# A two-layer attention and expert kernel: ternary weights loaded last, keys before values, and the router's steps placed earlier

### What is the reference?

```python
x = x + tanh(g_xattn[0]) * attention0(layernorm(x), ctx)     # 16 heads, image keys (257) and text keys (255), two softmaxes added
x = x + tanh(g_ffn[0])   * experts(layernorm(x))             # 64 experts, 8 per token
x = x + tanh(g_xattn[1]) * attention1(layernorm(x), ctx)     # 16 heads, masked keys, gated by a sigmoid
x = x + tanh(g_ffn[1])   * ternary_ffn(layernorm(x))         # weights rounded to -1, 0, 1 by their mean magnitude
```

```python
logits = x @ gate_weight.T
top_val, top_idx = lax.top_k(softmax(logits), 8)
# an expert that is only in second choices may be mapped to a similar one
xs = x[tok]                                  # token rows, ordered by expert
gate, up = split(ragged_dot(xs, gate_up_proj))
y = ragged_dot(silu(gate) * up, down_proj)
out = zeros_like(x).at[tok].add(y * w)
```

### What does the change do?

- The router's steps on TensorE move: batch 0's transpose, logits and ranks by two or three heads, batch 1's by two. Batch 2's logits and ranks now stand before and after the last values (stages -1 and -2), and its picks on VectorE after the last head.
- Batch 0's norm is cut in nine steps, one after the maxima of a head each (`norm_step`), where it stood in one piece at head 12. Batch 2's positions come before batch 3's norm.
- Attention 1's keys of two batches are computed, then the values of the two, where values and keys alternated batch by batch; splits, counts and flags follow that order.
- SyncE: the stacks of batches 0 and 1 are loaded before the wait for the scatters (the wait for all four stores becomes one for the first two), and the ternary weights after the expert loop.

```diff
--- before.py
+++ after.py
@@ -282,8 +282,10 @@
         Q_UNIT, K_UNIT = ([UNIT.index((kind, i)) for i in range(n)] for kind, n in (("q", 2), ("k", B)))
         ROUTES = B
 
-        ROUTE_PE = {(2, 15): ("flip", 0), (3, 0): ("logits", 0), (3, 4): ("rank", 0), (3, 8): ("flip", 1), (3, 9): ("logits", 1),
-                    (3, 12): ("rank", 1), (3, 15): ("flip", 2)}
+        ROUTE_PE = {(2, 12): ("flip", 0), (2, 14): ("logits", 0), (3, 1): ("rank", 0), (3, 6): ("flip", 1), (3, 7): ("logits", 1),
+                    (3, 10): ("rank", 1), (3, 15): ("flip", 2)}
+
+        NORM_STEP = {0: 0, 1: 1, 2: 2, 3: 3, 4: 4, 7: 5, 8: 6, 9: 7, 11: 8}
         PICKS = T * TOPK // P
 
         PROJ_BANKS = (0, 1, 6, 7)
@@ -457,28 +459,23 @@
             sp.dma_start(wo[:], d["wo1"].rearrange("(c p) n -> p c n", p=P)).then_inc(ld_o, 16)
             for n in range(RING):
                 load_weights(n, n, n)
-            for b in range(B - 1):
-                if b + 2 < B:
-                    sp.wait_ge(S["mm"], b + 1)
-                    load_ctx1(b + 2)
-                store_split(b)
-            sp.wait_ge(R["passes"], 1)
-            for w in range(2):
-                sp.dma_start(w12_raw[:, w], d[f"w{w + 1}"].rearrange("(c p) n -> p c n", p=P)).then_inc(W["ld"], 16)
-            full_rows = FF // P * P
-            sp.dma_start(w3[:, 0:FC - 1, :], d["w3"][0:full_rows].rearrange("(c p) n -> p c n", p=P)).then_inc(W["ld"], 16)
-            sp.dma_start(w3[0:FF - full_rows, FC - 1, :], d["w3"][full_rows:]).then_inc(W["ld"], 16)
-            sp.wait_ge(R["scat"], 16 * PICKS)
-            for n in range(RING):
-                load_tokens(n, n)
-            store_split(B - 1)
+            store_split(0)
+            store_split(1)
+            for b in range(2, B):
+                sp.wait_ge(S["v_mm"], b - 1)
+                load_ctx1(b)
             for r in range(2):
-                sp.wait_ge(s_st[r], 16 * B // 2)
+                sp.wait_ge(s_st[r], 16)
             for r in range(2):
                 sp.dma_start(Kst[r][ROWS + 1:ROWS + 2].rearrange("p h (i k) -> p (h i) k", k=L),
                              bc(aug[:, 0, 0:L].unsqueeze(1), [1, NH * 2, L])).then_inc(S["rows"], 16)
                 for half in range(2):
                     load_stacks(1, r, half, "k")
+            store_split(2)
+            sp.wait_ge(R["scat"], 16 * PICKS)
+            for n in range(RING):
+                load_tokens(n, n)
+            store_split(3)
             with sp.Fori(1, E // RING) as i:
                 for k in range(RING):
                     n = i * RING + k
@@ -486,6 +483,12 @@
                     load_tokens(n, k)
                     sp.wait_ge(M["y_mm"], n - RING + 1)
                     load_weights(n, n, k)
+            sp.wait_ge(R["passes"], 1)
+            for w in range(2):
+                sp.dma_start(w12_raw[:, w], d[f"w{w + 1}"].rearrange("(c p) n -> p c n", p=P)).then_inc(W["ld"], 16)
+            full_rows = FF // P * P
+            sp.dma_start(w3[:, 0:FC - 1, :], d["w3"][0:full_rows].rearrange("(c p) n -> p c n", p=P)).then_inc(W["ld"], 16)
+            sp.dma_start(w3[0:FF - full_rows, FC - 1, :], d["w3"][full_rows:]).then_inc(W["ld"], 16)
             passes = sp.value_load(evi[0:1, OVER:OVER + 1], min_val=0, max_val=OVER)
             with sp.If(passes > 0):
                 def load_pass(n, e):
@@ -836,8 +839,10 @@
                             if lay == 0 and (b, h) in ROUTE_PE:
                                 what, r = ROUTE_PE[b, h]
                                 {"flip": flip_route, "logits": logits, "rank": ranks}[what](r)
+                    beside_end(-1)
                     for chunk in range(GH):
                         values(G, chunk)
+                    beside_end(-2)
                     for u in units_of(lay):
                         flip_out(B - 1, 1, u)
                     beside_end(0)
@@ -861,10 +866,9 @@
             pe.wait_ge(vmask, 2 * B)
             pe.wait_ge(ld_o, 16)
             pe.wait_ge(R["const"], 1)
-            main(lambda stage: logits(2) if stage == 0 else None)
-
-
-            ranks(2)
+            main(lambda stage: logits(2) if stage == -1 else ranks(2) if stage == -2 else None)
+
+
             flip_route(ROUTES - 1)
             logits(ROUTES - 1)
             ranks(ROUTES - 1)
@@ -883,8 +887,7 @@
                 return 4 + 2 * (u % 2)
 
             pe.wait_ge(S["ld"], 16 * 4)
-            for b in range(B):
-                pe.wait_ge(ctx1_ld[b % 2], 16 * (b // 2 + 1))
+            def values1(b):
                 for k in range(KT):
                     if k % 2 == 0 and b:
                         pe.wait_ge(S["v"], 2 * (b - 1) + k // 2 + 1)
@@ -892,15 +895,24 @@
                         last = pe.matmul(ps[:, k // 2, (k % 2) * D:(k % 2 + 1) * D], ctx1[:, b % 2, c, k * P:(k + 1) * P], wv1[:, c, :],
                                          start=(c == 0), stop=(c == C - 1))
                 last.then_inc(S["v_mm"], 1)
-                if b == 0:
-                    counts()
-                    pe.wait_ge(R["lg_read"], 2 * ROUTES)
+
+            def keys1(b):
+                pe.wait_ge(ctx1_ld[b % 2], 16 * (b // 2 + 1))
                 bank = split_bank(b)
                 for half in range(C):
                     for c in range(C):
                         last = pe.matmul(ps[:, bank + half, :], wk1[:, c, half * P:(half + 1) * P], ctx1[:, b % 2, c, :],
                                          start=(c == 0), stop=(c == C - 1))
                 last.then_inc(S["mm"], 1)
+
+            pe.wait_ge(R["lg_read"], 2 * ROUTES)
+            for pair in range(B // 2):
+                keys1(2 * pair)
+                keys1(2 * pair + 1)
+                if pair == 0:
+                    counts()
+                values1(2 * pair)
+                values1(2 * pair + 1)
 
             def flip_tokens(n, r, k):
                 for c in range(C):
@@ -1063,7 +1075,7 @@
                         last.then_inc(F["out_mm"], 1)
 
 
-            main(lambda stage: widen(0, 2 * stage, 2 * stage + 2))
+            main(lambda stage: widen(0, 2 * stage, 2 * stage + 2) if stage >= 0 else None)
             widen(0, 4, FC)
             flip_norm(*HALVES[1], 6, F["xn"], F["xnT_mm"])
             narrow(0)
@@ -1199,13 +1211,18 @@
                 _, _, rest, all_parts = split1(u)
                 act.activation(all_parts[:, 1], rest, ACT.Copy).then_inc(S["mid"], 1)
 
-            for b in range(B):
+            def values1(b):
                 act.wait_ge(S["v_mm"], b + 1)
                 for i in range(2):
                     act.activation(V1[:, b, 2 * i:2 * i + 2, :, 0:HD],
                                    ps[:, i, :].rearrange("p (s h f) -> p s h f", s=2, h=NH), ACT.Copy).then_inc(S["v"], 1)
-                split1_high(b)
-                split1_mid(b)
+
+            for pair in range(B // 2):
+                for b in (2 * pair, 2 * pair + 1):
+                    split1_high(b)
+                    split1_mid(b)
+                values1(2 * pair)
+                values1(2 * pair + 1)
 
             def store(n, i, k):
                 act.wait_ge(M["y"], n + 1)
@@ -1338,6 +1355,28 @@
                 dve.tensor_tensor(resid[:, u % 2], ps[:, 2:4, :], parts[:, u % 2, 0], ALU.subtract).then_inc(r_ready, 1)
 
 
+            def norm_step(r, step):
+
+                lo, hi = QT * r, QT * r + QT
+                v, dst, t = var[:, lo:hi], rstd[:, lo:hi], newton[:, 0:QT]
+                if step < QT:
+                    ch.mark(dve.bn_stats(stats[:, lo + step, :], x[:, lo + step, :]))
+                elif step == 2:
+                    ch.settle()
+                    for i in range(lo, hi):
+                        ch.mark(dve.bn_aggr(mv[:, i, :], stats[:, i, :]))
+                    ch.settle()
+                elif step == 3:
+                    ch.link(dve.tensor_scalar(v, mv[:, lo:hi, 1], LN_EPS, None, ALU.add))
+                    ch.link(dve.tensor_scalar(dst.bitcast(I32), v.bitcast(I32), -0.5, MAGIC, ALU.mult, ALU.add))
+                elif step < 7:
+                    ch.link(dve.tensor_tensor(t, v, dst, ALU.mult))
+                    ch.link(dve.scalar_tensor_tensor(t, t, -0.5, dst, ALU.mult, ALU.mult))
+                    ch.link(dve.scalar_tensor_tensor(dst, t, 1.5, dst, ALU.add, ALU.mult))
+                else:
+                    i = lo + step - 7
+                    dve.tensor_scalar(xn[:, i, :], x[:, i, :], mv[:, i, 0:1], rstd[:, i:i + 1], ALU.subtract, ALU.mult).then_inc(R["xn"], 1)
+
             def route_stats(r):
                 moments(QT * r, QT)
 
@@ -1526,18 +1565,22 @@
                                     norm_rest(0)
                                 if h == OUT_HEAD:
                                     norm_low(0)
-                            if lay == 0 and b == B - 2 and h == MAX_HEAD:
-                                dve.wait_ge(A["misc_read"], misc_at[b - 1, "out"] + 1)
```

(49 more changed lines are left out.)

### What did one profiled run look like?

The page is one execution under the profiler, slowest core; times in us unless marked ns, Lnnn a source line. Parts: engine busy times, 40 slices in busy tenths (PEclk is TensorE's granted clock), DMA queues, the critical chain, the costliest instruction groups (busy, mean ns, idle before and its releaser), DMA issues.

```text
span 847.7 us, 11881 instructions
## 1 busy us (share of the span) xinstructions
PE 632.3 (75%) x3862; PEld 380.0 (45%) x3862; DVE 507.9 (60%) x1270; ACT 237.0 (28%) x357; POOL 171.7 (20%) x197
## 2 busy tenths in 40 slices
PE   4777688899775693189999999002447988898998
PEld 3343123344343462068888887002223334344555
DVE  5579877877665732135555555656877766662521
ACT  2233025555641041001111111001111554577210
POOL 3064100000077572000000000577740000000000
PEclk9889559999989696679999999556666699999999
DMA  7448594976322477978888887136520264400000
GB/s 198 131 104 158 118 267 58 265 87 216 101 94 101 136 234 246 145 200 261 260 265 260 262 261 215 56 93 157 149 80 19 30 82 59 58 2 2 1 25 26
DMA packets 100587, 116.15 MB, mean 137 GB/s; under 512 B 11480, under 2 KB 91452, under 8 KB 99004
## 3 DMA queue, kind: packets, MB, share of 16 engines
q1 hardware_dynamic: 81084, 86.18, 42.4%
q0 software_dynamic: 6144, 16.79, 6.5%
q10 hardware_dynamic: 13312, 12.59, 4.7%
HBM read 71.19 MB, written 44.04 MB: 136 GB/s over the span
## 4 chain that ended last, share of the span: by engine, by line
PE 42%; DVE 14%; DMA 14%; SPq 10%; issue 10%; POOL 8%; ACT 1%; POOLq 0%; ACTq 0%; DVEq 0%
PE ps L915 7%; PE ps L774 6%; DMA arena<-xs_d 5%; SPq L382 5%; PE ps L739 5%; PE ps L921 5%; POOL arena L621 5%; PE ps L755 5%; DVE r L1446 4%; POOL xs_d L604 3%; PE ps L1047 3%; DMA arena<-parts_d 3%; PE ps L1059 3%; PE ps L671 2%; PE ps L908 2%
## 5 line engine op out<-in xcount | busy, mean ns | idle before, releaser
L1446 DVE TENSOR_REDUCE r<-ps 128x1 bf16<-128x257 f32 (+2 forms) x384 | 172.1, 509 | 47.7 <-PE ps L739 45.3
L1143 ACT ACTIVATE arena<-ps 128x1024 f32<-128x1024 f32 x128 | 131.0, 1024 | 130.3 <-PE ps L755 128.3
L739 PE MATMUL ps<-arena 96*128 96x512 bf16 (+1 forms) x256 | 104.0, 455 | 34.4 <-DVE r L1446 18.8
L621 POOL DMA_INDIRECT arena<-ys_d,posi x64 | 71.7, 1120 | 229.5 <-issue 228.9
L604 POOL DMA_INDIRECT xs_d<-xn,posi x64 | 64.5, 1008 | 163.6 <-issue 155.0
L915 PE MATMUL ps<-arena 128*96 128x192 f32 x512 | 97.1, 334 | 0.1
L774 PE MATMUL ps<-arena 128*17 128x256 f32 x1152 | 90.9, 403 | 5.4 <-ACT r L1152 5.3
L755 PE MATMUL ps<-arena 98*128 98x256 bf16 x512 | 85.3, 293 | 2.5 <-DMA arena<-r 2.5
L915 PEld LDWEIGHTS ps<-arena 128*96 128x96 f32 x512 | 80.3, 167 | 1.0 <-issue 0.4
L1221 ACT ACTIVATE arena<-ps 96x192 f32<-96x192 f32 x64 | 20.9, 327 | 182.5 <-PE ps L915 182.5
L755 PEld LDWEIGHTS ps<-arena 98*128 98x128 bf16 x512 | 46.1, 103 | 46.3 <-issue 29.0
(11 more groups left out here) (196 smaller groups left out, 712.2 us busy)
## 6 DMA issues: line engine op xcount, KB each, us to landing
arena<-parts_d SPq DMA_DIRECT2D x96, 128.0 KB, 5.2
xs_d<-xnT SPq DMA_DIRECT2D x12, 1024.0 KB, 10.1
arena<-in_gu SPq DMA_DIRECT2D x64, 192.0 KB, 3.1
arena<-xs_d SPq DMA_DIRECT2D x64, 192.0 KB, 3.6
ys_d<-arena ACTq DMA_DIRECT2D x64, 192.0 KB, 3.7
arena<-parts_d SPq DMA_DIRECT2D x96, 64.0 KB, 6.0
arena<-in_dn SPq DMA_DIRECT2D x64, 96.0 KB, 3.5
parts_d<-arena SPq DMA_DIRECT2D x6, 768.0 KB, 3.7
```

Of the source, the lines that this page charges most:

```text
L621: pool.indirect_dma_start(yg[:, t % 2, j, :], None, results, bass.IndirectOffsetOnAxis(ap=posi[:, t, j:j + 1], axis=0), bounds_check=resul ...
L739: pe.matmul(ps[:, 4 + m % 2, :], Qst[b % 2][0:rows, h, t * P:(t + 1) * P], Kst[b % 2][0:rows, h, :], start=True, stop=True).then_inc(A["mx ...
L1143: act.activation(probs[:, n % 8].rearrange("p (a t) q -> p a (t q)", a=2), ps[:, 2 * (n % 2):2 * (n % 2) + 2, :], ACT.Exp, scale=SCALE).th ...
L1446: dve.tensor_reduce(negm[:, b % 2, t, seg, h:h + 1], ps[:, 4 + m % 2, lo:hi], AX.X, ALU.max, negate=True).then_inc(A["mx_red"], 1)
```

### What were the times without the change?

| what | value |
|---|---|
| time, median of 3 runs | 846.2 us (845.63 to 854.22) |
| profiled execution: its own time / its span | 849.44 us / 847.7 us |
| TensorE matmul busy | 632.3 us (75% of the span) |
| VectorE busy | 507.9 us (60%) |
| ScalarE busy | 237.0 us (28%) |
| GpSimd busy | 171.7 us (20%) |
| mean granted TensorE clock | 0.857 of full speed |
| transfers | 116.15 MB, mean 137 GB/s |

### What did the forecast say?

The prediction took the start of the expert loop, not throughput, to bound the kernel: 12 us at the first tokens plus 20 us at the fifth expert, less 5 us for late weights, net 27 us, so 819 us, range 808 to 834.

### Faster or slower?

Change in run time: -3.5%.

The changed kernel takes 817.5 us, median of 4 runs (816.69 to 818.41); the kernel before, run beside it, took 846.06 us. The ratio is 0.9645 with a 95% interval of 0.9594 to 0.9696. Ratios here leave disturbed runs out, so they can differ a little from the ratio of the medians.

What follows compares the result with a forecast made beforehand.

Steps and rivals of the forecast that it cites:

- What bounds the stretch: Start of the expert loop, not throughput, bounds; the fifth expert's load stands behind the last split's store and second layer's stacks.
- The 20 us of that wait: TensorE ahead of the fifth expert's token rows: of 22.93 us of waiting, 20 us expected back.
- The first positions and the scatters: GpSimd: first positions from 232.0 to about 225, no gap between scatters, last scatter at about 310 instead of 323.9.
- 12 us reach the first tokens: Start of the expert loop: of the earlier last scatter's gain, 12 us reach the first token rows.
- Late weights give back 5 us: End of expert loop: ternary weights loading there delay VectorE's quantization and the combining behind it by about 5 us.
- The counter-case of the prediction: SyncE still issues stacks when scatters land, late weights delay combinations 10 us: about 852 us; slower by over 1%, chance 0.02.

### Why was the prediction right, and which of its terms were mis-sized?

The forecast was 819 us, 27 us faster, by two gains (12 us at the first token rows, 20 us of the wait ahead of the fifth expert) and 5 us given back. Measured: 817.5 us, 28.6 us faster. The mechanism was right in the main; two terms were mis-sized, in opposite directions, and that the sum came so close is in part luck.

- **What bounds the stretch.** The claim was that the expert loop starts late because the fifth expert's token load stands in SyncE's queue behind the second layer's stacks. That is the main cause of the outcome, and it is shown: with the stacks put back behind the last store, and behind the wait for it, in the changed kernel, TensorE waits 19.98 us again ahead of the fifth expert and the time rises by 16.6 us, to 834.12. In the changed kernel the 22.93 us of before are gone and the fifth expert starts at 332.55 instead of 364.44. What the forecast left out is that about half of the wait lay behind the queue: in the kernel before the fifth expert's load was issued at 353.31 and still took 11.09 us to land, while the stacks' data filled the transfers:

```profile
353.31 11.09 DMA arena<-xs_d
```

- **The 20 us of that wait.** All 22.93 us of waiting went. From the first transposes to the fifth expert the stretch shrank by 21.9 us, slightly more than forecast.
- **The first positions and the scatters.** Forecast: positions at 225 and a last scatter at 310 without gaps. Measured: 223.4 and 308.5, GpSimd waiting 0.3 us for positions instead of 8.6. Counted from the start of batch 2, which was 3.3 us sooner in this trace for reasons ahead of the change, the last scatter moved by 12 us. With the routing steps alone moved, the kernel took 834.85 us, 11 us less than before.
- **"12 us reach the first tokens": the mis-sized term.** It was 10.0 us in the trace and 6.6 counted from the start of batch 2. The step that failed is that the first token rows follow the scatters. In the changed kernel SyncE issues stacks without a pause until 314.55, the token loads go out at 315.08, and beside the stacks' data they land only in time for 322.15, 7 us later, where they took 3 us before (329.21 to 332.11). With the stacks put back behind them, the first transposes came 10.7 us sooner than before, counted in the same way, and waited for no data; so the stacks in front cost some 4 us here. The counter-case of the prediction, a queue still busy with stacks when the scatters land, came true in this small part. How near it was shows when values and keys alternate again: the stacks are then issued until 325.83, TensorE waits 23.26 us for the first token rows, and the time is 828.3 us.
- **"Late weights give back 5 us": about 3.** The forecast gave no working for the 5. From the fifth expert to the first combination it takes 184.7 us in the changed kernel with the weights early and 184.9 in the kernel before with only the stacks moved, neither of which waits ahead of the fifth expert. With late weights it takes 188.7 us in the changed kernel, 188.0 with keys first and the new SyncE order alone, and 186.6 with values and keys alternating: 3.0 us between the means, of one trace each. The cost is not where it was put. VectorE's quantization does start 2.76 us late, but the first combination behind it still waits 5.75 us for gathered rows; what the trace shows in its place is the result stores beside the weights (5.1 us to landing instead of 3.7), for one of which the last result copy waits 2.06 us. At the other end of the loop, late weights are worth 7.0 us.
- **What the forecast did not see.** It had no term for computing the keys first. Against values and keys alternating they are worth 10.8 us here, 9.6 of them from the start of batch 2 to the fifth expert, because they bring the second split's store forward, and with it the stacks. The new SyncE order pays in full only with them: in the kernel before, the stacks moved alone took 834.14 us, and the two waits became one of 26.11 us.

From the start of batch 2 to the fifth expert the change took 28.5 us (forecast 32), and 1.9 us were lost behind it (forecast 5); the sum, 26.6, stands beside 27 forecast because the two errors nearly cancel. The spans of the two profiled executions differ by 32.8, of which 3.3 came ahead of the change; some 3 us of the rest fall behind the first combination, in a stretch that the change doesn't touch, and are not explained.

### What carries over to other kernels?

- A queue that issues in order is a resource with its own critical path. Look at what stands in it ahead of the transfer that an idle engine waits for, and whether that can be issued earlier, while the queue waits anyway and the transfers have room. The data of what was issued ahead stays in the way after its issues are done.
- Moving a block of issues ahead only pays as far as its inputs are there: ask what must be produced first (here the two splits' stores), and move that too, or the wait only changes its place.
- Load what is used last, last; but look at the transfers beside its new place, since the time won at the queue's head is partly paid there.

### What did the runs show of the hardware?

- **A block of loads holds up what is issued behind it twice here, by its issues and by its data.** SyncE took 16.75 us for the 30 issues of the stacks, 0.56 us each; with the stacks in the fifth expert's way they were issued for 16.04 us before its load could go out. The Trainium skill ("DMA: Bandwidth & Descriptors", Issuing engines are not separate DMA queues) says that spreading issues over several engines only saves the sequencer's time to start them, "which is usually small relative to the DMA itself". Here that time is not small, but it is the shorter of the two: the engines that move the data stayed full until the load had landed, in the kernel before for 26 us. Of the windows (us from and to, length, TensorE busy and its instructions, granted clock, share and rate of the transfers), two of the kernel before and then one of the changed kernel:

```profile
302.00:322.10 20.10, 16.11 (x54) 1.00 0.79 250
338.40:364.40 26.00, 3.11 (x19) 0.66 1.13 153
```

```profile
302.00:322.10 20.10, 15.02 (x47) 0.92 1.10 293
```

  Before, the stacks' data moved while TensorE did almost nothing; now it moves beside the keys and the last scatters, where the transfers had room. Token loads issued straight behind the stacks took 6.9 us to land in the changed kernel, 9.9 with the stacks put back behind the first four token loads, and 11.1 in the kernel before. With keys first and the new SyncE order alone, where SyncE first sat waiting for 5.4 us, they took 2.7. Whether another engine's queue would have served was not tried.
- **Waits cost clock too.** In the kernel before, the granted clock was 0.50 from 364.4 to 369.4 us, behind the 22.93 us of waiting, and the fifth expert's first eight matmuls of L915 took 2.77 us; two experts later eight took 1.47 us. In the changed kernel the first experts are slow and the fifth is not. Of the windows of the changed kernel, in the same columns:

```profile
322.10:326.40 4.30, 4.15 (x16) 0.50 0.70 236
...
330.05:335.00 4.95, 4.95 (x33) 1.00 0.56 163
```

  0.50 is the lower level, 1.2 of 2.4 GHz, 1.00 the upper. The Trainium skill ("TensorE: Matmul & The Clock Gate", What's actually happening) says that the throttled state is the default and that activity releases it; the trace agrees. The wait that went took one of two slow starts with it: behind it 16 matmuls took 4.96 us at 0.50 before, and from the fourth expert on 33 take 4.95 us at 1.00 now.
